# Three stages of a decoder block in one program block instead of three

### What does this kernel compute?

```python
x = x + attention(layernorm(x))            # 16 heads of 32, relative positions, plus a linear memory
x = x + cross(layernorm(x), ctx)           # ctx: 32 x 722 x 512
x = x + experts(layernorm(x))              # 8 experts of 256, the two best of each token

# attention: q, k, v projections with biases;
#   scores = (q k^T + q rel^T) / sqrt(32); local = softmax(scores) v
#   s = elu(q) + 1; global = (s M) / (s z + 1e-6); g = sigmoid(alpha)
#   out = (g local + (1 - g) global) Wo^T + bo
# cross: gelu_tanh(x ctx^T) ctx
# experts: logits = cosine(x, centroids) + x w_route^T; gates = softmax of the top 2
#   out = sum_e gate_e (gelu(x w1_e + b1_e) w2_e + b2_e)
```

### What was edited?

Each stage function no longer opens a block. It defines its five engine programs as plain functions and returns them; `decoder_block` opens one block at the end and calls, on each engine, the three programs one behind the other. The bodies of the programs are the same but for their indentation, and no wait is added. What lies between two blocks, the wait of every engine for all others, is in the program only at its end.

```diff
+Stage = namedtuple("Stage", ("sync", "gpsimd", "scalar", "vector", "tensor"))
...
-        phase_project(nc, sem, x, ctx_t, wq_t, bq, wk_t, bk, wv_t, bv, wo_t, bo, mem, z, alpha, rel_rev, ident, gate, npow,
+        project = phase_project(nc, sem, x, ctx_t, wq_t, bq, wk_t, bk, wv_t, bv, wo_t, bo, mem, z, alpha, rel_rev, ident, gate, npow,
                       eps, arena, norm, first, rel_d, q_d, k_d, v_d, mem_d)
...
-        phase_mix(nc, sem, x, ctx_n, ctx_t, ident, gate, npow, eps, first, norm, experts_load, q_d, k_d, v_d,
+        mix = phase_mix(nc, sem, x, ctx_n, ctx_t, ident, gate, npow, eps, first, norm, experts_load, q_d, k_d, v_d,
                   mem_d, rel_d, x2_d)
         ahead.close()
-        phase_experts(nc, sem, w1, b1, w2, b2, w_raw, ident, npow, norm, arena, x2_d, out)
+        experts = phase_experts(nc, sem, w1, b1, w2, b2, w_raw, ident, npow, norm, arena, x2_d, out)
+
+        with nc.Block() as block:
+
+            @block.sync
+            def _(sp):
+                project.sync(sp)
+                mix.sync(sp)
+                experts.sync(sp)
...
+            @block.tensor
+            def _(pe):
+                project.tensor(pe)
+                mix.tensor(pe)
+                experts.tensor(pe)
...
-        with nc.Block() as block:
-
-            @block.sync
-            def _(sp):
+        def sync(sp):
...
-            @block.tensor
-            def _(pe):
+        def tensor(pe):
...
+        return Stage(sync, gpsimd, scalar, vector, tensor)
```

More of the change, by code:

```diff
@@ L14 @@
+from collections import namedtuple
 from contextlib import ExitStack
@@ new lines, in tensor, with free, norm_t, head @@
+        def tensor(pe):
+            def free(g, name, more=True):
+                i = mm_order.index(name) - 4
+                if not more and mm_order[i][0] == "t" and i >= 0:
+                    i -= 4
+                if mm_order[i] == f"v{GV}":
+                    i -= 4
+                gg = g
+                if i < 0:
+                    if first(g):
+                        if name[0] == "h" and int(name[1]) < 4:
+                            pe.wait_ge(tlo_ok, (2, 3, 4, 1)[int(name[1])])
+                        return
+                    gg = g - 1
+                kind, m = mm_order[i][0], int(mm_order[i][1]) + 1
+                if kind == "h" and m <= HG:
+                    pe.wait_ge(q_ok, gg * HG + m)
+                elif kind == "h":
+                    pe.wait_ge(k_ok, gg * HG + m - HG)
+                elif kind == "d":
+                    pe.wait_ge(dadd_ok, gg * HG + m)
+                elif kind == "n":
+                    pe.wait_ge(mo_ok, gg * HG + m)
+                elif kind == "t":
+                    pe.wait_ge(tlo_ok, (gg + 1) * DC + m)
+                else:
+                    pe.wait_ge(v_ok, gg * GV + m)
+            def norm_t(g, part):
+                pe.wait_ge(xn_ok, (g + 1) * GB)
+                for c in part:
+                    if not first(g):
+                        free(g - 1, f"t{c}")
+                    for b in range(GB):
+                        last = nc.tensor.transpose(bank[f"t{c}"][:, b * T:(b + 1) * T], xn[:, b, c * P:(c + 1) * P],
+                                                   ident[0:T, 0:T])
+                    last.then_inc(t_ok, 1)
+            def head(g, par, n):
+                free(g, f"h{n}")
+                o = n % HG
+                if first(g) and o == 0:
+                    pe.wait_ge(s_wlo, n // HG + 1)
+                for c in range(DC):
+                    if n == 0:
+                        pe.wait_ge(tlo_ok, g * DC + c + 1)
+                    cols = slice(o * P, (o + 1) * P)
+                    last = mm3(nc, bank[f"h{n}"][:, 0:GT], (w_hi[:, n // HG, c, cols], w_lo[:, n // HG, c, cols]),
+                               (xnt_hi[par][:, c, :], xnt_lo[par][:, c, :]), c == 0, c == DC - 1)
+                last.then_inc(mm_ok, 1)
+            def value(g, par, b, more):
+                free(g, f"v{b}", more)
+                if first(g) and b == 0:
+                    pe.wait_ge(s_wlo, 3)
+                toks = slice(b * P, (b + 1) * P)
+                hi, lo = xnt_hi[par], xnt_lo[par]
+                if b == GV:
+                    toks, hi, lo = slice(0, P), rest_hi, rest_lo
+                    pe.wait_ge(rest_ok, NG)
+                for c in range(DC):
+                    last = mm3(nc, bank[f"v{b}"], (hi[:, c, toks], lo[:, c, toks]),
+                               (w_hi[:, 2, c, :], w_lo[:, 2, c, :]), c == 0, c == DC - 1)
+                last.then_inc(mm_ok, 1)
+            def relative_rows(g, n):
+                b, half = n // 2, n % 2
+                if first(g) and n == 0:
+                    pe.wait_ge(ld_rel, HP * DMA)
+                pe.wait_ge(q_ok, HG * (g + 1))
+                if n or not first(g):
+                    pe.wait_ge(ra_ok, ROUNDS * g + n)
+                for o in range(2):
+                    for j in range(HP):
+                        r = slice(j * HD, (j + 1) * HD)
+                        last = nc.tensor.matmul(p_r[0:T, j, o * WR:(o + 1) * WR], q_sb[r, b, 2 * half + o, :], rel[r, :],
+                                                start=True, stop=True)
+                last.then_inc(r_ok, 1)
+            def memory(g, o, more):
+                sg = (sg_hi[:, o, :], sg_lo[:, o, :])
+                if first(g) and o == 0:
+                    pe.wait_ge(s_zbd, HP + 1)
+                pe.wait_ge(sglo_ok, g * HG + o + 1)
+                free(g, f"d{o}", more)
+                mm3(nc, bank[f"d{o}"][:, 0:GT], (zm_hi[:, 0, o, :], zm_lo[:, 0, o, :]), sg, True, True).then_inc(den_ok, 1)
+                free(g, f"n{o}", more)
+                mm3(nc, bank[f"n{o}"][:, 0:GT], (zm_hi[:, 1, o, :], zm_lo[:, 1, o, :]), sg, True, True).then_inc(num_ok, 1)
+            def group(g, par, more):
+                for n in range(HG + 1):
+                    head(g, par, n)
+                memory(g, 0, more)
+                relative_rows(g, 0)
+                head(g, par, HG + 1)
+                relative_rows(g, 1)
+                head(g, par, HG + 2)
+                memory(g, 1, more)
+                relative_rows(g, 2)
+                head(g, par, HG + 3)
+                relative_rows(g, 3)
+                value(g, par, 0, more)
+                memory(g, 2, more)
+                relative_rows(g, 4)
+                if more:
+                    norm_t(g + 1, range(2))
+                value(g, par, 1, more)
+                relative_rows(g, 5)
+                value(g, par, 2, more)
+                memory(g, 3, more)
+                relative_rows(g, 6)
+                if more:
+                    norm_t(g + 1, range(2, DC))
+                else:
+                    value(g, par, GV, more)
+                relative_rows(g, 7)
+            pe.wait_ge(s_id, 2)
+            norm_t(0, range(DC))
+            groups(pe, group)
@@ new lines, in gpsimd, with step @@
+        def gpsimd(pool):
+            def step(i, par):
+                b = i + 1
+                if there(b):
+                    pool.wait_ge(ld_x, 2 * DMA * (b + 1))
+                    nc.gpsimd.tensor_tensor(xin[:], xin[:], bo_row[:], ALU.add).then_inc(xb_ok, 1)
+                b = i + 2
+                if there(b):
+                    pool.wait_ge(rsum_ok, b + 1)
+                    for n in range(HG):
+                        h = slice(n * HP, (n + 1) * HP)
+                        nc.gpsimd.tensor_tensor(sc[:, h, :], sc[:, h, :],
+                                                rsum[:, h].unsqueeze(2).to_broadcast([T, HP, T]),
+                                                ALU.mult).then_inc(prob_ok, 1)
+                if final(i):
+                    norm.centroid_power(pool)
+                    norm.scale(pool, 0)
+                b = i + 1
+                if there(b):
+                    pool.wait_ge(mv_ok, b + 1)
+                    nc.gpsimd.tensor_tensor(rstd[:], mv[:, 1:2], eps[0:T, 0:1], ALU.add).then_inc(var_ok, 1)
+                    pool.wait_ge(var_ok, b + 1)
+                    nc.gpsimd.tensor_tensor(rstd[:], rstd[:], npow[0:T, 0:1], ALU.pow).then_inc(rstd_ok, 1)
+            pool.wait_ge(ld_bo, DMA)
+            steps(pool, step)
@@ new lines, in scalar, with step @@
+        def scalar(act):
+            def step(i, par):
+                if final(i):
+                    norm.centroid_squares(act)
+                    for b in range(GB):
+                        norm.hi(act, 0, 0, b, p_n[b])
+                    for b in range(GB):
+                        norm.square(act, 0, b)
+                b = i + 1
+                if there(b):
+                    if after(b, 1):
+                        act.wait_ge(pv_ok, b)
+                    for n in range(HG):
+                        act.wait_ge(pt_ok, HG * b + n + 1)
+                        nc.scalar.activation(pt[:, n * HP:(n + 1) * HP, :].rearrange("k h q -> k (h q)"),
```

(270 more changed lines are left out.)

1761 lines of the change are left out of this document (691 added, 1070 removed).

### Where does the old version spend its time?

The page is one execution under the profiler, slowest core; times in us unless marked ns, Lnnn a source line. Parts: engine busy times, 40 slices in busy tenths (PEclk is TensorE's granted clock), DMA queues, the critical chain, the costliest instruction groups (busy, mean ns, idle before and its releaser), DMA issues. The chain is left out here.

```text
span 1637.2 us, 29558 instructions
## 1 busy us (share of the span) xinstructions
PE 1532.1 (94%) x10132; PEld 1233.4 (75%) x10132; DVE 843.5 (52%) x1603; ACT 787.0 (48%) x2055; POOL 227.0 (14%) x296
## 2 busy tenths in 40 slices
PE   5999999965999999999999988999999999999997
PEld 4888888853555555555555547999999999999997
DVE  6666666635455545555554535554544353435332
ACT  4555555535777767776777624422222222222211
POOL 1000000002322332233223203200000000000000
PEclk9999999986999999999999997999999999999998
DMA  5777666687899999999998843321111111111011
GB/s 148 249 232 225 224 224 224 213 259 172 237 281 275 259 259 282 271 249 271 280 268 245 256 128 106 110 56 36 31 31 32 31 31 32 32 31 40 1 41 31
DMA packets 163308, 262.00 MB, mean 160 GB/s; under 512 B 61778, under 2 KB 90578, under 8 KB 160030
## 3 DMA queue, kind: packets, MB, share of 16 engines
q1 hardware_dynamic: 163230, 260.97, 54.6%
HBM read 180.86 MB, written 80.08 MB: 159 GB/s over the span
## 5 line engine op out<-in xcount | busy, mean ns | idle before, releaser
L1484 ACT ACTIVATE arena<-p_ph,p_b_col 128x400 f32<-128x400 f32 x128 | 76.0, 594 | 392.8 <-PE p_ph L57 391.1
L1584 DVE TENSOR_TENSOR arena<-arena,p_pg 128x400 f32<-128x400 f32 x128 | 72.9, 570 | 319.0 <-ACT arena L1484 316.8
L1044 ACT ACTIVATE p_sc<-p_sc,p_nmax 100x100 f32<-100x100 f32 x512 | 185.5, 364 | 56.3 <-DVE p_nmax L1093 56.3
L55 PE MATMUL p_pout<-p_hg_hi,p_w_lo 128*128 128x400 f32 x512 | 183.6, 359 | 1.9 <-DVE p_hg_lo L1590 1.8
L57 PE MATMUL p_pout<-p_hg_hi,p_w_hi 128*128 128x400 f32 x512 | 176.8, 345 | 0.0
L56 PE MATMUL p_pout<-p_hg_lo,p_w_hi 128*128 128x400 f32 x512 | 176.6, 345 | 0.0
L1263 PE MATMUL p_px<-p_cn_raw,p_gt 128*100 128x512 f32 (+1 forms) x384 | 172.9, 600 | 0.5 <-ACT p_gt L1064 0.5
L1236 PE MATMUL p_pup<-p_ct_raw,p_xnt 128*100 128x360 f32 (+1 forms) x512 | 163.0, 471 | 0.1
L1236 PEld LDWEIGHTS p_pup<-p_ct_raw,p_xnt 128*100 128x100 f32 x512 | 82.4, 166 | 67.0 <-issue 5.1
L1000 POOL TENSOR_TENSOR p_sc<-p_sc,p_rsum 100x400 f32<-100x400 f32 x128 | 107.2, 869 | 159.8 <-DVE p_rsum L1128 159.8
L1263 PEld LDWEIGHTS p_px<-p_cn_raw,p_gt 128*100 128x100 f32 (+1 forms) x384 | 62.0, 168 | 86.5 <-issue 85.8
(11 more groups left out here) (243 smaller groups left out, 3372.1 us busy)
## 6 DMA issues: line engine op xcount, KB each, us to landing
p_ct_raw<-in_ctx_t SPq DMA_DIRECT2D x32, 1444.0 KB, 6.4
p_cn_raw<-in_ctx_n SPq DMA_DIRECT2D x32, 1280.0 KB
rel_scratch<-p_rs SPq DMA_DIRECT2D x32, 1194.0 KB
p_xt<-rel_scratch SPq DMA_DIRECT2D x32, 600.0 KB
p_w_raw<-in_w SPq DMA_DIRECT2D x32, 256.0 KB, 2.7
q_scratch<-p_q SPq DMA_DIRECT2D x8, 800.0 KB, 5.3
k_scratch<-p_k SPq DMA_DIRECT2D x8, 800.0 KB, 8.0
mem_scratch<-p_w_raw SPq DMA_DIRECT2D x8, 800.0 KB, 3.9
```

The costliest lines, as they stand in the source:

```text
L55: nc.tensor.matmul(out, w[1], x[0], start=first, stop=False)
L1044: last = nc.scalar.activation(sc[:, h, :], sc[:, h, :], ACT.Exp, bias=nmax[:, h:h + 1], scale=SCALE, accum_out=sums[:, h:h + 1])
L1484: nc.scalar.activation(h[:, f % 2, :], p_h[f % 2][:, 0:GT], ACT.Gelu, bias=b1_col[:, f:f + 1]).then_inc(gelu_ok, 1)
L1584: nc.vector.tensor_tensor(h[:, f % 2, :], h[:, f % 2, :], p_g[:, 0:GT], ALU.mult).then_inc(mul_ok, 1)
```

### What were the times without the change?

| | |
|---|---|
| median of 3 runs | 1640.99 us (1637.72 to 1642.69) |
| profiled execution, its own time | 1639.04 us |
| its span in the trace | 1637.2 us |
| TensorE busy (matmuls) | 1532.1 us, 94% |
| VectorE, ScalarE, GpSimd busy | 843.5, 787.0, 227.0 us |
| first stage | from 0 to about 367 us |
| second stage | from about 367 to about 982 us |
| third stage | from about 982 us to the end |
| TensorE busy from 360 to 380 us | 3.34 of 20 us, granted clock 0.50 |
| TensorE busy from 970 to 990 us | 13.54 of 20 us |

### Faster or slower?

Change in run time: -0.67%.

The changed kernel takes 1629.3 us (median of 7 runs, 1626.51 to 1633.93) against 1640.47 us for the kernel before (7 runs, 1637.72 to 1642.69). The ratio is 0.9933, with a 95% interval from 0.9918 to 0.9947: 11.2 us less, or by the interval 8.7 to 13.5 us. The two profiled executions have spans of 1637.2 us and 1624.7 us, 12.5 us apart; the profiled one of after was its fastest run.

The account below looks back on a forecast made before the run. The prediction took the second stage to be held by TensorE and the transfers, with gains only at the boundaries: 10.0 + 2.0 = 12.0 us, so 1640.99 - 12.0 = 1629.0 us. The range was 1624 to 1635.5 us.

Parts of the forecast that it names:

- TensorE's wait at the first boundary: First boundary: TensorE has nothing to do for 13.95 us while SyncE issues eight small stores the next scores don't need.
- the first scores would start 12.2 us earlier: Start of the second stage: scores of batch 0 start at about 355.1 us instead of 367.34.
- batch 1's additions: Early second stage: adding batch 1's scores ends at about 376.8 us instead of 386.78, 10.0 us gained.
- The 6 us: Early second stage: estimated time for batch 1's relative scores to land after SyncE's load at about 368 us.
- the second stage would be the same and only shifted: Second stage after batch 1's additions: held by TensorE and the transfers, unchanged, only shifted by the 10.0 us gained.
- the second boundary would give 1.5 us in ScalarE and about 0.5 by earlier loads: Second boundary: ScalarE's next copy follows its last work, 1.5 us; third stage's loads issued earlier, about 0.5 us.
- The sum: Both boundaries together: 10.0 + 2.0 = 12.0 us gained.
- The way to a slower kernel: Second stage: early scores collide with stores, 0.5 us lost in each of 32 steps, 1645 us; slower by over 0.3%: 0.03.

### Why was the prediction right?

The main cause of the 11.2 us is the wait at the first boundary. In the kernel before, every engine waited there until SyncE had issued eight small stores of v, and TensorE stood idle for 13.95 us; with that boundary alone taken away the kernel took 1627.55 us against 1640.87 (ratio 0.9916, 0.9898 to 0.9935), and with the three blocks kept but the eight stores made one, it took 1632.64 us and TensorE's wait was 4.52 us. In the profiled executions the stretch across the first boundary, from the last copy of the first stage to the additions of batch 1, is 11.05 us shorter, and the other stretches together are 1.45 us shorter.

- That TensorE's wait at the first boundary was for SyncE's eight stores, and for nothing that the next scores need: right. The bracket fell from 13.95 to 1.67 us when the wait was gone, and to 4.52 us when it stayed but SyncE had less to issue.
- That the first scores would start 12.2 us earlier: right. Counted from the last copy of the first stage they start 12.27 us earlier (13.88 against 1.61 us). That they could not be followed at once by batch 1's was also foreseen: SyncE still issued the stores first, for 9.78 us, and TensorE waited 13.80 us between the two batches for the load of k.
- That batch 1's additions would be held up by its relative scores, some 6 us after their issue, and so gain 10.0 us and not 12: right in kind, slightly short in size. The 6 us were an estimate for which no row was given. VectorE waited 3.02 us for just that load, which had landed at 372.85 us, 6.7 us after the start of its issue. It was issued at 366.15 us, earlier than the 368 forecast, mostly since the first stage was 0.84 us and the eight issues 0.74 us shorter in this execution, and the gain was 11.05 us counted from the last copy.
- That from there on the second stage would be the same and only shifted: it held for 542 us of it (542.14 against 542.11 us), but not for the first 37. The stretch from the additions of batch 1 to the first addition of x2 took 37.74 us instead of 36.44, and gave back 1.3 us. In its last part the granted clock was 0.74, where it had been 0.93 in the kernel before; of that below.
- That the second boundary would give 1.5 us in ScalarE and about 0.5 by earlier loads: the traces have 1.56 us up to ScalarE's copy of the routing weights, and 0.32 us behind it. The size was right and the reason incomplete. ScalarE's last square was the last to end, at 982.30 us, but from 982.57 us on the copy waited for a preparation of GpSimd (1.45 us in ScalarE's bracket), which without the boundary has ended some 5 us ahead of the copy. The 0.32 us are not shown to come from earlier loads: counted from the copy, x is loaded 0.5 us earlier (984.41 us in the kernel before, 971.71 us in the changed one), but the expert weights are not (985.33 and 973.16 us). With only the second boundary taken away the kernel took 1636.79 us, 4.1 us less (ratio 0.9974, 0.9963 to 0.9985), and what that has over the trace is not explained. Nor do the parts add up by medians: the first boundary alone gave 13.3 us, the second alone 4.1, both together 11.2.
- The sum was 12.0 us. The traces have 11.05 - 1.30 + 0.03 + 1.56 + 0.32 = 11.7 us in these terms and 0.84 us that the first stage was shorter, which the change doesn't touch; the medians have 11.2 us. The two errors, 1.05 us too little and 1.3 us too much, nearly cancelled, and the kernel before came out at 1640.47 us over seven runs where the forecast had started from 1640.99. That 1629.0 met 1629.3 so closely is in part luck.
- The way to a slower kernel, a poorer rhythm in each of 32 steps, did not happen: the long stretch of the second stage is 542.05 to 542.23 us in all six kernels that were profiled (before, after and four variants), whatever was done at its start.

### What carries over to other kernels?

A barrier between stages costs what the last engine comes behind the others, so ask who is last, and look at the queue that issues the DMAs too: its time appears in no engine's busy share. A gap that is taken away is worth only what can move into it; follow the chain to the next thing that is late (here a load that was issued behind the same stores), and take the gain there and not at the gap. An earlier issue behind transfers that are still under way need not be an earlier landing: here a load issued 8.4 us earlier landed 4.7 us later. Merging small DMAs can move the wait to the next one, and a merged DMA whose outer dimension is 8 may use half of the DMA engines.

### What did the runs show of the hardware?

**Issuing takes as long as the queues make it.** Eight stores of 32 KB took SyncE 10.52 us, one store of the same 256 KB 0.75 us; but the DMA issue that came behind the single store then took 9.53 us in the kernel with three blocks and 12.97 us in that with one, and 1.04 us in the kernel before, where the DMA share was 0.04 from 368 to 370 us, just ahead of it. During the two long issues the share was 0.83 to 1.12 (362 to 370 us) and 0.66 to 1.17 (358 to 370 us). So the long issue times go with transfers issued earlier that are still under way, and not with the instruction itself.

**One DMA need not use all 16 DMA engines.** The eight separate stores of 32 KB posted 16 completions each. One store of the same 256 KB, with 8 outer blocks, posted 9, the last of them 16.2 us after the issue (355.94 to 372.11 us). The eight separate ones were issued over 9.78 us and had all landed 12.4 us after the first issue.

**TensorE's clock after a pause differs from execution to execution.** The two rates 0.50 and 1.00 in the records are 1.2 and 2.4 GHz. After the pauses at the first boundary all kernels are at 0.50, and get back to 1.00 with dips between. The last stretch ahead of the first addition of x2, in the kernel before, after, and with the second boundary only (view by stretch: the stretch, its length, busy time and number of matmuls; the first shows TensorE alone, the others the other engines too; the last three numbers are the granted clock, the DMA share and GB/s):

```profile
415.00:423.22 8.22, 8.00 (x40) 0.93 1.08 264
```

```profile
403.10:412.63 9.53, 9.45 (x36) 5.24 (x39) 4.54 (x7) 7.63 (x27) 1.27 (x1) 0.74 0.97 238
```

```profile
414.20:425.41 11.21, 11.13 (x60) 6.32 (x57) 4.98 (x7) 8.12 (x30) 1.65 (x2) 0.68 0.74 197
```

TensorE is busy for almost all of each, and where the clock is 0.68 or 0.74 the stretch is longer. The kernel with the second boundary only does the same as the kernel before at this place and yet needs 39.38 us instead of 36.44 from batch 1's additions on. Over the six profiled executions, one of each kernel, this stretch is 36.44 to 40.29 us. These 4 us are nearly as much as the runs of one kernel are apart (1637.72 to 1642.69 us before), and more than the whole second boundary. That the clock differs between runs of one kernel stands in the list of runs. Of eleven runs of the kernel before, the two with a mean granted clock of 0.974 took 1642.28 and 1642.31 us, and the three with 0.977 took 1637.55, 1639.26 and 1640.87 us. The Trainium skill, "TensorE: Matmul & The Clock Gate", section "Part 1: The HAM clock gate (the "warmup" mystery)", says too that one kernel has more matmuls at the low clock in one run than in another; the runs agree, with the numbers above.
